# Constants loaded inside the main program, and VectorE finishing each first half, in a two-layer graph kernel

### What does this kernel compute?

```python
# layer 0
q, k, v = x @ Wq + bq, x @ Wk + bk, x @ Wv + bv            # 8 heads of 32
scores = where(adj == 0, -inf, q @ k.T / sqrt(32))
h = softmax(scores) @ v @ Wo + bo
x1 = layernorm(h + x) * gamma0 + beta0
# layer 1
agg = concat over labels d of ((adj == d) / count) @ x1
out = relu(agg @ Wd.T + bd)
r = sigmoid(out @ Wri.T + bri + x1 @ Wrh.T + brh)
z = sigmoid(out @ Wzi.T + bzi + x1 @ Wzh.T + bzh)
n = tanh(out @ Wni.T + bni + r * (x1 @ Wnh.T + bnh))
y = layernorm((1 - z) * n + z * x1) * gamma1 + beta1
```

### What does the change do?

Four things change. The block in front, its barrier and its three semaphores go; its loads are issued at the head of the first step in the order Wk, first half of xT, columns, second half of xT, Wq, adjacency, Wv, each with a semaphore of its own, and the first projection waits for Wk and the first half alone. The fills of one row of kst move from VectorE to GpSimd. In the first step the four products of values move behind eight more score tiles, with four tiles between them instead of two. And where GpSimd applied gamma and beta in two passes over 128x1024, VectorE now makes (y - mean) * gamma and then * rstd + beta, in two times four operations of 128x256.

```diff
--- before.py
+++ after.py
@@ -57,7 +57,6 @@
 TILES = NT * H
 COLUMNS = ("bv", "bq", "bk", "bd", "bri", "brh", "bzi", "bzh", "bni", "bnh")
 ALL_01 = N // 4
-N_CONST = 4
 N_SETUP = 5
 N_LATE = 7
 PAIRS = QUARTERS * NT * 2
@@ -242,7 +241,7 @@
         GP = [ctx.enter_context(nc.psum_tensor(f"GP{i}", [P, N], F32)) for i in range(2)]
         GB = [GP[i // 2][:, i % 2 * HALF:(i % 2 + 1) * HALF] for i in range(4)]
 
-        names = """full_made setup_in late_in wv_in bias_ps setup_made bo_in xT_in x1_in adjn_in0 adjn_in1 adjt_in0 adjt_in1 adjt_in2 adjt_in3
+        names = """k_in q_in cols_in x_first x_second ident_zero ident_made query_scaled bias_sums full_made setup_in late_in wv_in bias_ps setup_made bo_in xT_in x1_in adjn_in0 adjn_in1 adjt_in0 adjt_in1 adjt_in2 adjt_in3
             proj_ps hi_made lo_made stack_moved00 stack_moved01 stack_moved10 stack_moved11 vals_ps vals_sb bias_made edge_made more_read
             score_ps score_sb exp_made shift_ps shift_sb shift_moved0 shift_moved1 recsum_made shift_rounded excess_made excess_exp sum_shifted
             st_ps prob_made prob_masked pv_done att_sb sums_ps sums_sb sums_out rec_in
@@ -259,45 +258,6 @@
 
 
         s = {n: nc.alloc_semaphore(n) for n in names}
-        const_in, ident_zero, const_vec = (nc.alloc_semaphore(n) for n in ("const_in", "ident_zero", "const_vec"))
-        with nc.Block() as block:
-            @block.sync
-            def _(sp):
-                for k in "qk":
-                    sp.dma_start(w0[k][:, :, :], a["W" + k].rearrange("(c p) n -> p c n", p=P)).then_inc(const_in, 16)
-                sp.dma_start(cols[:, :, :], a["columns"]).then_inc(const_in, 16)
-                sp.dma_start(xT[:, :, :], a["xT"][0].rearrange("(c p) n -> p c n", p=P)).then_inc(const_in, 16)
-                for i in range(2):
-                    sp.dma_start(adj_n[i][:, :], a["adj"][0, i * P:(i + 1) * P, :]).then_inc(s[f"adjn_in{i}"], 16)
-                sp.dma_start(w0["v"][:, :, :], a["Wv"].rearrange("(c p) n -> p c n", p=P)).then_inc(s["wv_in"], 16)
-
-            @block.vector
-            def _(dve):
-                dve.memset(more_any[:, :], -float(B * ALL_01))
-                dve.memset(minus_half[:, :], -0.5)
-                for g in range(G):
-                    dve.memset(kst[g][SROW:SROW + 1, :, :].bitcast(F32), 1.0)
-                dve.wait_ge(const_in, 16 * N_CONST)
-                dve.tensor_scalar(col["bq"][:, :], col["bq"][:, :], SCALE, None, ALU.mult)
-                dve.tensor_scalar(w0["q"][:, :, :], w0["q"][:, :, :], SCALE, None, ALU.mult)
-                for k in "rz":
-                    dve.tensor_tensor(col[f"b{k}i"][:, :], col[f"b{k}i"][:, :], col[f"b{k}h"][:, :], ALU.add).then_inc(const_vec, 1)
-                dve.wait_ge(const_vec, 2)
-                for k in "rz":
-                    dve.tensor_scalar(col[f"b{k}i"][:, :], col[f"b{k}i"][:, :], 0.5, None, ALU.mult)
-
-            @block.gpsimd
-            def _(pool):
-                pool.memset(ident[:, :], 0.0).then_inc(ident_zero, 1)
-                pool.memset(ones[:, :], 1.0)
-                pool.memset(half_power[:, :], -0.5)
-                pool.wait_ge(ident_zero, 1)
-                pool.affine_select(out=ident[:, :], in_=ident[:, :], compare_op=ALU.not_equal, fill=1.0, base=0,
-                                   pattern=[[-1, P]], channel_multiplier=1)
-
-        nc.clear_and_free_semaphores([const_in, ident_zero, const_vec])
-        nc.all_engine_barrier()
-
         def programs(s, b, update, prepare, before=0, after=0, general=0):
 
             attend = update and not general
@@ -381,6 +341,14 @@
 
                 def first_loads():
 
+                    sp.dma_start(w0["k"][:, :, :], a["Wk"].rearrange("(c p) n -> p c n", p=P)).then_inc(s["k_in"], 16)
+                    sp.dma_start(xT[:, :, 0:HALF], a["xT"][0, :, 0:HALF].rearrange("(c p) n -> p c n", p=P)).then_inc(s["x_first"], 16)
+                    sp.dma_start(cols[:, :, :], a["columns"]).then_inc(s["cols_in"], 16)
+                    sp.dma_start(xT[:, :, HALF:N], a["xT"][0, :, HALF:N].rearrange("(c p) n -> p c n", p=P)).then_inc(s["x_second"], 16)
+                    sp.dma_start(w0["q"][:, :, :], a["Wq"].rearrange("(c p) n -> p c n", p=P)).then_inc(s["q_in"], 16)
+                    for i in range(2):
+                        load_adj(0, i)
+                    sp.dma_start(w0["v"][:, :, :], a["Wv"].rearrange("(c p) n -> p c n", p=P)).then_inc(s["wv_in"], 16)
                     move_part(0, 1)
                     move_part(0, 0)
                     load_adj(0, 2)
@@ -564,6 +532,8 @@
 
                     if prepare:
                         r = (SHIFT_AT, TILES + 1)[g]
+                        if not update and g == 0:
+                            pe.wait_ge(s["ident_made"], 1 + G)
                         pe.wait_ge(s["score_sb"], up("score_sb", r - 1 - g))
                         pe.wait_ge(s["shift_rounded"], up("shift_rounded", g + 1))
                         pe.transpose(shift_bank(g)[0:GH * NT, 0:P], shift_r[:, g * GH:(g + 1) * GH, :].bitcast(F32).rearrange("p h t -> p (h t)"),
@@ -576,6 +546,13 @@
                         pe.wait_ge(s["xT_in"], up("xT_in", 16))
                     if i == 1 and update:
                         pe.wait_ge(s["counts_sb"], up("counts_sb", 1))
+                    if i == 0 and not update:
+                        pe.wait_ge(s["k_in"], 16)
+                        pe.wait_ge(s["x_first"], 16)
+                    if i == 1 and not update:
+                        pe.wait_ge(s["x_second"], 16)
+                    if i == 2 and not update:
+                        pe.wait_ge(s["query_scaled"], 1)
                     if i > 1 and update:
                         pe.wait_ge(s["lo_made"], up("lo_made", i - 1))
                     elif i > 1:
@@ -855,11 +832,12 @@
                     for i in range(4, 8):
                         project(0, i)
                         score_tiles(1)
+                    score_tiles(8)
                     pe.wait_ge(s["wv_in"], 16)
                     for i in range(4):
                         values(0, i)
-                        score_tiles(2)
-                    score_tiles(20)
+                        score_tiles(4)
+                    score_tiles(4)
                     pe.wait_ge(s["setup_in"], 16 * N_SETUP)
                     pe.wait_ge(s["vals_sb"], 4)
                     for c in range(DC):
@@ -1052,6 +1030,10 @@
                         act.wait_ge(s["stack_moved01"], up("stack_moved01", PART))
                     bank = 2 + i % 2
                     if not update:
+                        if i == 0:
+                            act.wait_ge(s["cols_in"], 16)
+                        if i == 2:
+                            act.wait_ge(s["query_scaled"], 1)
                         act.activation(first_full[g][k][:, nh * HALF:(nh + 1) * HALF], GB[bank][:, :], ACT.Identity,
                                        bias=col[("bq", "bk")[k]][:, g:g + 1]).then_inc(s["full_made"], 1)
                         return
@@ -1192,12 +1174,11 @@
                         for i in range(4, 8):
                             project(0, i)
                             score_tiles(1)
-                        for i in range(4):
-                            values(i)
-                            score_tiles(2)
-                        score_tiles(2)
+                        score_tiles(10)
                         for i in range(NT):
                             look_through(i)
+                            if i < 4:
+                                values(i)
                             score_tiles((4, 4, 4, 8, 4, 4, 4, 15)[i])
                         excess_exp()
                         return
@@ -1308,8 +1289,15 @@
                     if f == before and prepare:
                         dve.wait_ge(s["stack_moved10"], up("stack_moved10", 2 * PART))
                     for t in range(4):
-                        dve.tensor_scalar(final[:, t, :], GB[banks[t // 2]][:, t % 2 * D:(t % 2 + 1) * D], mv2[:, t, 0:1],
-                                          rstd2[:, t:t + 1], ALU.subtract, ALU.mult).then_inc(s["fin_normed"], 1)
+                        dve.scalar_tensor_tensor(final[:, t, :], GB[banks[t // 2]][:, t % 2 * D:(t % 2 + 1) * D], mv2[:, t, 0:1],
+                                                 row["g1"][:, :], ALU.subtract, ALU.mult).then_inc(s["fin_normed"], 1)
+                    for t in range(4):
+                        dve.wait_ge(s["fin_normed"], up("fin_normed", 4 * f + t + 1))
+                        last = dve.scalar_tensor_tensor(final[:, t, :], final[:, t, :], rstd2[:, t:t + 1],
+                                                        row["b1"][:, :], ALU.mult, ALU.add)
+                        if t == 2:
+                            last.then_inc(s["fin_scaled"], 1)
+                    last.then_inc(s["fin_made"], 1)
 
                 def normalise(j):
 
@@ -1531,6 +1519,17 @@
```

(26 more changed lines are left out.)

### Where does the old version spend its time?

How to read it: one execution, slowest core, us unless ns; L and a number is a source line. 1 busy time by engine, 2 the same in 40 slices (tenths; PEclk the granted TensorE clock), 3 DMA queues, 4 the chain that set the end, 5 groups by cost and what they waited for, 6 DMA issues and landing times. The chain is left out here.

```text
span 1907.7 us, 21928 instructions
## 1 busy us (share of the span) xinstructions
PE 1771.8 (93%) x7374; PEld 833.8 (44%) x7397; DVE 1627.4 (85%) x2464; ACT 1359.3 (71%) x2005; POOL 192.0 (10%) x160
## 2 busy tenths in 40 slices
PE   7879999899999999899998999999999999989894
PEld 2433454435444354443544344443554335543342
DVE  5898988898899988999888988889889998889722
ACT  2887678875887758876788758887588776887321
POOL 0000021001011020110200101100201102011202
PEclk8759999899998999999998999989999899989997
DMA  6613432234312442033422343124430244210000
GB/s 162 187 61 106 92 121 81 85 94 111 110 46 85 100 127 100 24 112 91 131 88 85 77 99 130 56 74 111 127 98 25 96 94 133 99 40 29 17 18 23
DMA packets 70645, 169.04 MB, mean 89 GB/s; under 512 B 14129, under 2 KB 26482, under 8 KB 70514
## 3 DMA queue, kind: packets, MB, share of 16 engines
q1 hardware_dynamic: 66050, 150.83, 27.4%
q0 software_dynamic: 4480, 16.78, 2.5%
HBM read 99.89 MB, written 17.33 MB: 61 GB/s over the span
## 5 line engine op out<-in xcount | busy, mean ns | idle before, releaser
L1114 ACT ACTIVATE scores<-scores,negmax 128x1024 f32<-128x1024 f32 x480 | 549.0, 1145 | 157.9 <-DVE negmax L1418 155.8
L1373 DVE TENSOR_TENSOR ground<-ground,edge 128x1024 f32<-128x1024 f32 x512 | 595.4, 1218 | 52.7 <-ACT ground L1091 52.6
L1091 ACT ACTIVATE ground<-SP 128x1024 f32<-128x1024 f32 x512 | 497.1, 1026 | 200.5 <-PE SP L659 195.7
L1418 DVE CUSTOM_DVE_ANT_0 scores<-SP,bias 128x1024 f32<-128x1024 f32 x472 | 566.4, 1221 | 57.8 <-PE SP L522 33.2
L659 PE MATMUL SP<-qst,kst 97*128 97x512 f32 x1024 | 381.3, 480 | 6.4 <-ACT ground L1091 2.1
L522 PE MATMUL SP<-kst,qst 96*128 96x512 f32 x896 | 357.7, 495 | 20.2 <-DVE negmax L1418 19.7
L659 PEld LDWEIGHTS SP<-qst,kst 97*128 97x128 f32 x1024 | 177.7, 202 | 254.2 <-ACT ground L1091 204.2
L682 PE MATMUL GP<-ground,vals 128*32 128x512 f32 x2048 | 281.8, 623 | 3.0 <-DVE ground L1373 2.7
L522 PEld LDWEIGHTS SP<-kst,qst 96*128 96x128 f32 x896 | 158.0, 190 | 160.2 <-issue 72.7
L1672 POOL TENSOR_SCALAR small<-mv 128x4 f32<-128x4 f32 x16 | 9.7, 605 | 847.4 <-DVE mv L1299 847.4
L1114 ACT ACTIVATION_READ_ACCUMULATOR scores<-scores,negmax 128x1 f32 x480 | 90.2, 188 | 0.0
(11 more groups left out here) (153 smaller groups left out, 2012.6 us busy)
## 6 DMA issues: line engine op xcount, KB each, us to landing
adj_n<-in_adj SPq DMA_DIRECT2D x64, 512.0 KB, 4.3
turned<-in_adjT SPq DMA_DIRECT2D x32, 512.0 KB, 4.4
kst<-adj_t SPq DMA_DIRECT2D x120, 128.0 KB, 2.4
qst<-scores SPq DMA_DIRECT2D x84, 128.0 KB, 2.4
xT<-in_xT SPq DMA_DIRECT2D x8, 1024.0 KB, 8.0
qst<-final SPq DMA_DIRECT2D x128, 64.0 KB, 2.0
adj_t<-in_adjT SPq DMA_DIRECT2D x16, 512.0 KB, 3.9
x1c<-in_adjT SPq DMA_DIRECT2D x16, 512.0 KB, 3.5
```

What stands on the lines that cost most here:

```text
L1091: act.activation(probs[q % PSLOTS][:, 2 * hp:2 * hp + 2, :], SP[p % 2][:, :].rearrange("p (h n) -> p h n", h=2), ACT.Exp).then_inc(s["prob ...
L1114: act.activation(tile, tile, ACT.Exp, scale=-1.0, bias=negmax[:, h, t:t + 1], accum_out=rowsum[:, h, t:t + 1]).then_inc(s["exp_made"], 1)
L1373: dve.tensor_tensor(tile, tile, bc(edge[:, t, j % NH * HALF:(j % NH + 1) * HALF], [P, 2, HALF]), ALU.min).then_inc(s["prob_masked"], 1)
L1418: dve.tensor_tensor_reduce(out=tile, in0=bank[:, :], in1=bias[t % BIAS_SLOTS][:, :], scale=-1.0, scalar=-NEG_INF, op0=ALU.add, op1=ALU.min ...
```

### What were the times without the change?

| | before |
|---|---|
| median of three runs | 1908.69 us (1905.04 to 1910.1) |
| the profiled execution, its own time | 1909.26 us |
| its span, first to last instruction | 1907.7 us |
| mean granted TensorE clock | 0.948 |
| TensorE busy | 1771.8 us (93%) |
| VectorE busy | 1627.4 us (85%) |
| ScalarE busy | 1359.3 us (71%) |
| GpSimd busy | 192.0 us (10%) |

### What was expected?

The prediction named no single bound: waits at the front, direct tiles, first halves and end change, the rest stays untouched. 4.5 + 2 - 2 + 3.5 = 8 us off 1908.7 gives 1900.7; predicted 1900.5 us, between 1893 and 1907.

### What happened to the run time?

The kernel now needs 0.56% less time.

| | before | after |
|---|---|---|
| median | 1909.96 us (1905.04 to 1911.13, 6 runs) | 1898.75 us (1895.75 to 1900.46, 6 runs) |
| ratio to before | 1 | 0.9944 (95%: 0.9930 to 0.9957) |
| span of the profiled execution | 1907.7 us | 1897.5 us |
| mean granted TensorE clock in it | 0.948 | 0.951 |

The change is 10.7 us faster by the ratio, with an interval of 8.2 to 13.4 us.

The account below looks back on a forecast made before the run.

Parts of the forecast that it names:

- front: Start of the program: first matmul at 6 to 7 us instead of 11.34, a dependent chain behind it; 4.5 us off.
- end: From the start of the last norms to the store's issue: 7.66 us become 4.1, 3.5 us off.
- direct tiles: First step, score tiles 8 to 15 and adj_t's load: moving the value products behind these tiles saves net 2 us.
- first halves: Finishing first halves, eight times: VectorE gains about 1.6 us, GpSimd's passes stop; net 0.3 us each, 2 us lost.
- The other side: Slower case: VectorE's extra 1.6 us holds score tiles eight times, value products starve VectorE 5 us; about 1914 us, slower 0.06.

### Why was the prediction right, and where its steps missed?

The forecast was 1900.5 us, from 8 us gained (its sum gives 1900.7); measured were 1898.75 us, 10.7 us gained by the ratio. The direction and the two large terms, front and end, held. The two middle terms, 2 us gained by the direct tiles and 2 us lost by the first halves, both missed, in opposite directions. That they cancel in the sum is luck.

**Main cause.** Two ends of the program became shorter, and the pipeline between them stayed as it was. With only the front changed (no block and barrier, loads in the new order, first projection from half of xT) the kernel was 8.2 us faster (5.7 to 10.7), and with only the very last half finished by VectorE 4.2 us faster (2.5 to 5.7).

**Front: forecast 4.5 us off, start at 6 to 7 us.** Right in mechanism, too small. TensorE started at 6.07 us instead of 11.34, 5.27 us earlier, and with only the front changed it started at 5.42 us and the first step ended 5.9 us earlier. The start that was forecast gives 4.3 to 5.3 us, so 4.5 was taken near its low end, and nothing behind the start used up a part: the scaled query weights were ready at 9.93 us, before the second key projection was through. Making the first projection of the changed kernel wait for all of xT again put the start at 8.64 us and the time at 1902.68 us (ratio 0.9972 instead of 0.9944). So the half load brings about half of the earlier start, and in time 3.9 us by the medians, 5.3 by the ratios.

**Direct tiles: forecast 2 us off by moving four value products behind them.** This is the step that failed. Done alone, the move made the kernel 3.6 us slower (1.7 to 5.3); taken out of the changed kernel it made no measurable difference (ratio 0.9943 against 0.9944, with room for some 4 us either way). The prediction took the products' time off the tiles that VectorE waited for, and took the stretch for one at low clock (the mean from 60 to 115 us is 0.57). But with the products in place the direct tiles, four score tiles whose multiplication adj_t's load waits for, ran at full clock (0.98 from 47 to 68 us), and the clock fell only behind them, where VectorE was the busy engine. With the move alone it fell some 20 us earlier (0.51 from 47 to 68 us, 0.98 from 68 to 82), the four matmuls of a direct tile took 3.75 us instead of 1.98, and VectorE's wait for adj_t grew from 1.22 us to 2.16. From the last score tile ahead of the direct ones to the first behind them VectorE needed 13.58 us instead of 12.09: 1.5 us lost where 3 were to be gained. All eight traces agree: over the direct tiles the clock was at half in the three kernels with the products moved, and full in the five without the move. That it fell because TensorE had less work there is inferred; no run changed TensorE's work without moving a product, and ScalarE's four copies of the products out of PSUM moved with them each time. And the traces show about 2 us lost by the end of the first step, not the whole 3.6.

**First halves: forecast 2 us lost, 0.3 us in each graph.** Too pessimistic. In graph 0 the norms held VectorE from 324.26 to 327.41 us, 3.15 us, where the old four operations held it from 325.62 to 327.43, 1.81 us: 1.34 us more, not the 1.6 estimated (and eight times 0.3 is 2.4, not 2). Against them stand 1.24 us of the bias cast, which fell from 1.93 us to 0.69 when GpSimd's passes stopped, so 0.1 us is left. With nothing changed but the final norms, and the clock's low stretches where they were before, four graphs cost 0.14 us together. Of the shared port the Trainium skill, "SBUF — State Buffer", section "Who interferes with whom", says that a two-port operation of VectorE (its list names cast and tensor_scalar) and a GpSimd operation exclude each other, and that a VectorE operation with two SBUF inputs contends with one of GpSimd that reads SBUF. The trace agrees with both: besides the cast, the reset gate's multiply of the last graph took 1.42 us under a GpSimd pass before and 0.69 after, while score tiles, which read one operand from PSUM, took 1.22 us under the pass and without. The cast and the multiply both ended 0.55 us behind the end of the pass they had met, so they waited for it and were not merely slowed. Before:

```profile
327.59 2.36 POOL L1683 TENSOR_TENSOR final<-final,row_g 128x1024 f32<-128x1024 f32 x1 [2.76 <-DVE final L1311]
...
1864.05 2.36 POOL L1685 TENSOR_TENSOR final<-final,row_b 128x1024 f32<-128x1024 f32 x1
...
1865.54 1.42 DVE L1452 SCALAR_TENSOR_TENSOR ground<-ground 128x512 f32<-128x512 f32 x1 [4.00 <-ACT ground L1169]
```

After:

```profile
1860.25 0.69 DVE L1440 SCALAR_TENSOR_TENSOR ground<-ground 128x512 f32<-128x512 f32 x1 [2.66 <-ACT ground L1151]
```

**End: forecast 3.5 us off.** Right to the digit at the place it spoke of: 7.66 us from the start of the norms to the store's issue became 4.16. Its two parts were each some 0.4 us off and made up for each other: the eight operations took 3.2 us, not 3.6, and from their end to the store's issue went 0.9 us, not 0.5. With only the very last half finished by VectorE the kernel gained 4.2 us, which agrees within its interval.

**The other side.** The feared 1914 us needed the full price of VectorE's work eight times, and VectorE starved by the value products. The first didn't happen. Something of the second did: with only the value products moved, the kernel was 3.6 us slower.

**What stays open.** The front's 8.2, the move's -3.6 to 0 and all the final norms' 6.1 us add up to 10.7 to 14.3 us, inside or near the measured 8.2 to 13.4; finer than that the runs don't resolve. The final norms are the least sure of these: made without any other change they gave 6.1 us, but on top of the new front only 2.7 us (ratio 0.9957 without them, 0.9943 with them, the products in their old place in both). The front's 8.2 us against 5.9 us of lead in its trace, and whether the first halves gave 0 or up to 2 us (6.1 against 4.2), lie within the intervals. Two traces alone don't settle it either: with only the front changed, the lead over the kernel before grew from 5.1 us at the first store of x1 to 8.7 at the last, with nothing changed in between.

### What carries over to other kernels?

Before taking a filler off a stretch where another engine waits for TensorE, look at the granted clock there and behind it: without the filler a half-clock stretch may come earlier, onto the very work that somebody waits for, and that work then takes twice as long. In front of a program count what the first matmul really needs, and order and split the loads by that; here block, barrier and order gave half of the earlier start and splitting one 1 MB load the other half. Moving work between GpSimd and VectorE has to be priced with what their overlap slowed, not by the work alone.

### What did the hardware show that wasn't expected?

- The profiled lead of one kernel over another isn't steady. Between the changed kernel and the one before it went from 4.0 us at 132 us to 1.35 at 254 us, over work that is the same in both, while the granted clock differed (0.98 against 0.93 from 145 to 170 us). With only the front changed it grew from 5.1 to 8.7 us over seven graphs of equal work. Two profiles can be compared to a microsecond only where their clocks agree.
- The runs' spread follows the clock too: of six runs of the changed kernel, the one with a mean granted clock of 0.955 took 1895.75 us, and the slowest, with 0.950, took 1900.46 us. Over the 42 runs of the kernel before that ran beside the experiments, time and mean clock correlate at -0.81, with about 1 us for each thousandth of the clock.
- Filling one row of 4096 numbers took GpSimd 3.5 us, as long as VectorE (3.47 us): two fills in 6.96 us, all of it hidden now, where before the second fill ended at 9.66 us, when the loads landed.
